# A new fill of the first layer, and biases folded into the weights of the second layer's attention by a shifted norm, in a two-layer kernel on one core

### Which function is being tuned?

```python
mod = (silu(c) @ wmod).reshape(1, 6, 1, -1)
sa, ca, ga, sb, cb, gb = ...           # |ga| and |gb| are kept at 0.25 or more
x = x + ga * attention(layernorm(x) * (1 + ca) + sa)
x = x + gb * ffn(layernorm(x) * (1 + cb) + sb)
```

### What was edited?

- The fill of layer 0: modulation of layer 0 is computed and copied by itself, before that of layer 1; 1+c for layer 0 comes after the first quarter of the norm statistics instead of after all four; the norm, transpose, QKV product and exponent of pairs 0 and 1 run side by side, pair 1 in PSUM banks 6, 2 and 5. Six small extra matmuls (`keep_clock`) stand before pair 0's sum over heads. The steps of the pipeline begin at 0.
- Layer 1's attention: the normalized tokens get 0.25 added (`SHIFT`), so that each row sums to 32. Each bias becomes a constant row spread over the weight matrix (`MIX`, `UNIT` = 1/32), made by one 128x128 matrix product per weight block: `weight_q`, `weight_kv`. The scaling of W1 on ACT, the 16 one-column products of step 0, the bias rows of the last steps, the AB column, the second matmul of `attend` and the transpose of the last matrix are gone. Gate, output gate and output bias rows come from one matmul (`row_vectors`). POOL multiplies WO1 by a gate row once, and computes the shifted norm's offset in one more small operation per tile.

The core of the diff:

```diff
+UNIT = 1.0 / (D * SHIFT)
 FILL = (20, 4, 0, 0)
...
@@ -286,11 +284,19 @@
 
             return [i + k if 0 <= i + k < PAIRS else None for k in (3, 2, 1, 0, -1, -2)]
 
-        STEPS = range(-3, PAIRS + 2)
+        STEPS = range(PAIRS + 2)
 
         def yb(p):
 
             return 3 if p == PAIRS - 1 else 2
+
+        def zb(p):
+
+            return 6 if p == 1 else 0
+
+        def qb(p, j):
+
+            return (2, 5)[j] if p == 1 else j
 
         OUT = (1, 5, 6, 0)
...
# ScalarE
             nc.scalar.activation(SC[:, :], CM[:, :], ACT.Silu).then_inc(S("silu_c"), 1)
-            act.wait_ge(S("mod_ps"), 1)
-            nc.scalar.activation(MOD[:, :, :], B[5][:, 0:12].rearrange("p (l m) -> p l m", l=2), ACT.Copy)\
-                .then_inc(S("mod_sb"), 1)
+            def modulation(l):
+                act.wait_ge(S("mod_ps"), l + 1)
+                nc.scalar.activation(MOD[:, l, :], B[(7, 4)[l]][:, 0:6], ACT.Copy).then_inc(S("mod_sb"), 1)
+
+            modulation(0)
 
             def front_hT(p):
                 act.wait_ge(S("zT_ps"), p + 1)
                 if p == 0:
                     act.wait_ge(S("one_c"), 1)
                     act.wait_ge(S("mod_sb"), 1)
-                nc.scalar.activation(HT[:, p % 2, :], B[0][:, 0:256], ACT.Identity, bias=MOD[:, 0, 0:1],
+                nc.scalar.activation(HT[:, p % 2, :], B[zb(p)][:, 0:256], ACT.Identity, bias=MOD[:, 0, 0:1],
                                      scale=ONEC[:, 0, 0:1]).then_inc(S("hT"), 1)
 
             def front_qkv(p):
...
                 for j in range(2):
-                    nc.scalar.activation(QKV[:, p % 2, j, :], B[j][:, 0:3 * D], ACT.Copy).then_inc(S("qkv_sb"), 1)
+                    nc.scalar.activation(QKV[:, p % 2, j, :], B[qb(p, j)][:, 0:3 * D], ACT.Copy)\
+                        .then_inc(S("qkv_sb"), 1)
 
             def front_exp(p):
...
-            def w1_scale(w):
-
-                nc.scalar.activation(W1s[:, w, :], W1[:, w, :], ACT.Copy, scale=ONEC[:, 1, 0:1])\
-                    .then_inc(S("w1_scaled"), 1)
-
+            def weight_q(h):
+
+                act.wait_ge(S("prep_ps"), 1 + h)
+                for n in range(4):
+                    c = 4 * h + n
+                    nc.scalar.activation(WQT[:, c, :], B[1 + h][:, 128 * n:128 * n + 128], ACT.Identity,
+                                         bias=BQU[:, c:c + 1]).then_inc(S("prep_sb"), 1)
+
+            front_hT(0)
+            front_hT(1)
+            front_qkv(0)
+            front_qkv(1)
+            front_exp(0)
+            modulation(1)
+            front_exp(1)
+            front_hT(2)
+            mid_tvT(0, 0)
+            mid_tvT(0, 1)
+            act.wait_ge(S("gate_ok"), 1)
+            act.wait_ge(S("wd0_in"), 16)
+            nc.scalar.activation(WD0g[:, :], WD0i[:, :], ACT.Identity, scale=GT[:, 0, 1:2]).then_inc(S("wd0_scaled"), 1)
             for i in STEPS:
                 n, f, a, m, b, _ = lead(i)
...
                     act.wait_ge(S("wd0_ps"), 1)
                     nc.scalar.activation(WD0[:, :, :], B[7][:, 0:384].rearrange("p (c d) -> p c d", c=C0),
                                          ACT.Copy, scale=1.0 / (127.0 * 127.0)).then_inc(S("wd0_ok"), 1)
-                    for w in (1, 2):
-                        w1_scale(w)
                 if a is not None:
                     mid_tvT(a, 0)
...
-                if i == -1:
-
-                    act.wait_ge(S("gate_ok"), 1)
-                    act.wait_ge(S("wd0_in"), 16)
-                    nc.scalar.activation(WD0g[:, :], WD0i[:, :], ACT.Identity, scale=GT[:, 0, 1:2])\
-                        .then_inc(S("wd0_scaled"), 1)
-                    act.wait_ge(s_w1, 144)
-                    w1_scale(0)
-                if i == 0:
-
-                    act.wait_ge(S("prep_ps"), 1)
-                    for h in range(2):
-                        nc.scalar.activation(WQT[:, 4 * h:4 * h + 4, 0:128],
-                                             B[5 + h][:, :].rearrange("p (c d) -> p c d", c=4), ACT.Copy)\
-                            .then_inc(S("prep_sb"), 1)
 
...
+                if g == 0:
+                    act.wait_ge(S("bias_ok"), 1)
+                    weight_q(0)
+                    weight_q(1)
+            act.wait_ge(S("a_ps"), 1)
+            nc.scalar.activation(A1[:, 0:512], B[0][:, :], ACT.Copy).then_inc(S("a_sb"), 1)
+            act.wait_ge(S("kv_zero"), 2)
+            for h in range(2):
+                act.wait_ge(S("kv_ps"), h + 1)
+                nc.scalar.activation(KV[0:64, 4 * h:4 * h + 4, 0:64],
+                                     B[(5, 2)[h]][0:64, :].rearrange("p (c k) -> p c k", c=4)[:, :, 0:64], ACT.Copy)\
+                    .then_inc(S("kv_sb_a"), 1)
             act.wait_ge(S("do_ps"), 1)
             nc.scalar.activation(DO[:, 0:4, :], B[0][:, :].rearrange("p (c d) -> p c d", c=4), ACT.Copy)\
                 .then_inc(S("do_sb_a"), 1)
-            act.wait_ge(S("mc_ps"), 1)
-            nc.scalar.activation(MC[:, :], B[4][:, 0:128], ACT.Copy).then_inc(S("mc"), 1)
...
# TensorE
-                    if p >= 1 and j == 0:
-                        pe.wait_ge(S("qkv_sb"), 2 * p)
-                    last = mm(B[0][:, 128 * j:128 * j + 128], Z[:, p % 2, j, :], ident, start=True, stop=True,
+                    if p >= 2 and j == 0:
+                        pe.wait_ge(S("qkv_sb"), 2 * p if p > 2 else 2)
+                    last = mm(B[zb(p)][:, 128 * j:128 * j + 128], Z[:, p % 2, j, :], ident, start=True, stop=True,
                               is_transpose=True)
...
             front(0)
-            pe.wait_ge(S("silu_c"), 1)
-            for l in range(2):
+            front(1)
+
+            def modulation(l):
+                if l == 0:
+                    pe.wait_ge(S("silu_c"), 1)
                 pe.wait_ge(S(f"wmod_in{l}"), 16)
                 for m in range(6):
-                    last = mm(B[5][:, 6 * l + m:6 * l + m + 1], WM[:, l, D * m:D * m + D], SC[:, l:l + 1],
+                    last = mm(B[(7, 4)[l]][:, m:m + 1], WM[:, l, D * m:D * m + D], SC[:, l:l + 1],
                               start=True, stop=True)
-            last.then_inc(S("mod_ps"), 1)
+                last.then_inc(S("mod_ps"), 1)
+
+            modulation(0)
...
-                else:
+                elif p >= 2:
                     pe.wait_ge(S("qkv_sb"), 2 * p)
                 if p >= 3:
                     pe.wait_ge(S("h2T"), p - 2)
                 for j in range(2):
-                    last = mm(B[j][:, 0:3 * D], HT[:, p % 2, 128 * j:128 * j + 128], WQKV0[:, :],
+                    last = mm(B[qb(p, j)][:, 0:3 * D], HT[:, p % 2, 128 * j:128 * j + 128], WQKV0[:, :],
                               start=True, stop=True)
                 last.then_inc(S("qkv_ps"), 1)
 
...
-            def bias_row(n):
+            def weight_q(h):
+
+                if h == 0:
+                    pe.wait_ge(S("h2T"), PAIRS)
+                    pe.wait_ge(S("x2"), PAIRS)
+                for n in range(4):
+                    last = mm(B[1 + h][:, 128 * n:128 * n + 128], W1[:, 0, 512 * h + 128 * n:512 * h + 128 * n + 128],
+                              MIX[:, :], start=True, stop=True)
+                last.then_inc(S("prep_ps"), 1)
+
+            def weight_kv(n):
 
                 if n == 0:
+                    pe.wait_ge(S("mix"), 1)
+                    pe.wait_ge(s_w1, 128)
                     pe.wait_ge(S("qkv_sb"), T)
-                else:
-                    pe.wait_ge(S("brow_sb"), n)
-                mm(B[0][:, :], MOD[:, 1, 0:1].broadcast_to([128, 128]),
-                   W1[:, 1 + n // 2, 512 * (n % 2):512 * (n % 2) + 512], start=True, stop=True)\
-                    .then_inc(S("brow_ps"), 1)
+                if n == 1:
+                    pe.wait_ge(S("x1"), T)
+                if n >= 2:
+                    pe.wait_ge(S("kv_w"), n - 1)
+                mm(B[KB[n % 2]][:, :], MIX[:, :], W1[:, 1 + n // 2, 512 * (n % 2):512 * (n % 2) + 512], start=True, stop=True)\
+                    .then_inc(S("kv_w_ps"), 1)
+
+            def row_vectors():
+
+                pe.wait_ge(S("wd0_ok"), 1)
+                pe.wait_ge(S("diag"), 3)
+                mm(B[7][:, 0:384], ones, DG[:, :, :].rearrange("p k d -> p (k d)"), start=True, stop=True)\
+                    .then_inc(S("rowb_ps"), 1)
 
             def z3T(g):
...
+            def keep_clock(n):
+
+                for _ in range(n):
+                    mm(B[7][:, 0:128], ident, ident, start=True, stop=True)
+
+            front_qkv(0)
+            front_qkv(1)
+            modulation(1)
+            front(2)
+            keep_clock(6)
+            mid_sum_heads(0, 0)
+            mid_sum_heads(0, 1)
+            mid_fold(0, 0)
+            mid_fold(0, 1)
             for i in STEPS:
                 n, f, a, m, b, _ = lead(i)
                 if f is not None:
                     front_qkv(f)
-                if i == 1:
-                    pe.wait_ge(S("prep_sb"), 2)
```

(231 more changed lines are left out.)

54 lines of the change are left out of this document (18 added, 36 removed).

### What did one profiled run look like?

One profiled execution on the slowest core, in us unless ns is written; L12 is line 12 of the kernel. 1 busy time (PEld: TensorE's weight loads), 2 busy tenths in 40 slices (PEclk: granted clock), 3 DMA queues, 4 the chain that ended last, 5 costly groups with the idle time before them and its releaser, 6 DMA issues.

```text
span 306.7 us, 4754 instructions
## 1 busy us (share of the span) xinstructions
PE 246.2 (80%) x1396; PEld 181.5 (59%) x1396; DVE 181.7 (59%) x565; ACT 117.6 (38%) x247; POOL 180.6 (59%) x268
## 2 busy tenths in 40 slices
PE   8557889999999998599997966899989997777500
PEld 3425687887787876488796534467655664444300
DVE  2526851789986883441566579567666664444505
ACT  1043653776674833212107174343434223332100
POOL 2479631589897842534127054777777777777730
PEclk9858955999997999899999598999999999999955
DMA  6998000000000000000000042222121211122177
GB/s 175 373 375 338 3 1 0 0 3 0 2 0 3 0 0 3 0 0 0 2 2 1 0 109 33 51 53 55 52 53 52 53 54 51 52 51 52 49 203 216
DMA packets 17288, 19.33 MB, mean 63 GB/s; under 512 B 2704, under 2 KB 14608, under 8 KB 17008
## 3 DMA queue, kind: packets, MB, share of 16 engines
q1 hardware_dynamic: 14048, 12.90, 13.5%
q0 software_dynamic: 2496, 5.16, 6.6%
q10 hardware_dynamic: 720, 0.98, 0.9%
HBM read 14.36 MB, written 4.67 MB: 62 GB/s over the span
## 4 chain that ended last, share of the span: by engine, by line
PE 46%; POOL 16%; DVE 13%; DMA 9%; issue 9%; ACT 4%; SPq 2%; POOLq 0%; DVEq 0%; ACTq 0%
PE bank L898 5%; PE bank L916 4%; DMA WM<-z_rows,GI 4%; PE bank L606 4%; PE bank L619 4%; PE bank L578 4%; POOL WM L1527 3%; PE bank L556 3%; POOL RS L1377 3%; PE bank L832 3%; DMA X<-x_in_dram 3%; PE bank L815 2%; DMA W1s<-y_rows 2%; DVE ST L963 2%; POOL y_rows L1535 2%
## 5 line engine op out<-in xcount | busy, mean ns | idle before, releaser
L1527 POOL DMA_INDIRECT WM<-z_rows,GI x39 | 37.9, 971 | 15.7 <-issue 8.5
L1535 POOL DMA_INDIRECT y_rows<-W,DI x39 | 38.4, 985 | 12.3 <-issue 9.4
L898 PE MATMUL bank<-WGU,W 128*128 x78 | 39.9, 595 | 0.0
L1322 DVE TENSOR_SCALAR W<-bank,WROW 128x128 f32<-128x128 f32 x39 | 13.7, 351 | 31.1 <-PE bank L916 24.8
L508 ACT ACTIVATE W<-bank 128x256 f32<-128x256 f32 x39 | 15.0, 384 | 42.5 <-PE bank L898 42.5
L916 PE MATMUL bank<-WD1g,A 128*128 x156 | 26.4, 292 | 1.6 <-DVE A L1315 1.5
L916 PEld LDWEIGHTS bank<-WD1g,A 128*128 128x128 f32 x156 | 20.4, 190 | 9.2 <-issue 7.9
L606 PE MATMUL bank<-H2T,WGU 128*128 128x256 f32 x96 | 25.3, 391 | 0.0
L890 PEld LDWEIGHTS bank<-CF,WM 128*128 128x128 f32 x39 | 5.4, 140 | 32.1 <-DMA WM<-z_rows,GI 25.1
L1382 POOL TENSOR_SCALAR NMK<-MV 128x2 f32<-128x2 f32 (+1 forms) x20 | 4.6, 230 | 31.5 <-DVE MV L1032 21.9
L556 PE MATMUL bank<-WQKV,HT 128*128 128x384 f32 x32 | 17.1, 673 | 6.7 <-ACT HT L349 6.7
(11 more groups left out here) (217 smaller groups left out, 569.1 us busy)
## 6 DMA issues: line engine op xcount, KB each, us to landing
WGU<-wgu_dram SPq DMA_DIRECT2D x1, 2048.0 KB, 10.4
W1s<-y_rows SPq DMA_DIRECT2D x6, 256.0 KB, 5.1
z_rows<-Z SPq DMA_DIRECT2D x4, 260.0 KB, 4.9
X<-x_in_dram SPq DMA_DIRECT2D x4, 256.0 KB, 8.5
WD<-wd_dram SPq DMA_DIRECT2D x1, 1024.0 KB, 11.9
out_dram<-X SPq DMA_DIRECT2D x4, 256.0 KB, 2.6
WM<-wmod_dram ACTq DMA_DIRECT2D x2, 384.0 KB, 6.9
WM<-z_rows,GI POOLq DMA_INDIRECT x39, 2.6
```

Of the source, the lines that this page charges most:

```text
L898: mm(B[2 + j % 2][:, :], XT[j % 3], w[:, bass.ds(e * (2 * FE), 2 * FE)], start=True, stop=True)\
L1527: G.indirect_dma_start(GX[j % GATHERS], None, z_dram.ap(), bass.IndirectOffsetOnAxis(GI[:, j:j + 1].bitcast(U32), 0))\
L1535: G.indirect_dma_start(y_dram.ap(), bass.IndirectOffsetOnAxis(DI[:, j:j + 1].bitcast(U32), 0), YX[j % SCATTERS], None).then_inc(S(f"scatte ...
```

### How long did it take before?

| | |
|---|---|
| time, median of 3 runs | 306.99 us (305.12 to 307.06) |
| the profiled execution: its time, its span | 308.56 us, 306.7 us |
| PE busy in the span | 246.2 us (80%) |
| PEld busy | 181.5 us (59%) |
| DVE busy | 181.7 us (59%) |
| ACT busy | 117.6 us (38%) |
| POOL busy | 180.6 us (59%) |
| chain that ended last, by engine | PE 46%, POOL 16%, DVE 13%, DMA 9%, issue 9%, ACT 4% |

### What happened to the run time?

Change in run time: -2.9%.

| | before | changed kernel |
|---|---|---|
| median | 306.40 us (305.12 to 307.06, 4 runs) | 300.25 us (296.68 to 304.81, 4 runs) |
| ratio, 95% interval | | 0.9714 (0.966 to 0.9767) |
| profiled execution: time, span | 308.56 us, 306.7 us | 304.81 us, 303.0 us |

The kernel is faster. The ratio leaves out executions with a lower granted clock, the profiled one of the changed kernel among them, so it is smaller than the quotient of the medians (0.980).

What follows compares the result with a forecast made beforehand. Three stretches were taken as each bound by a chain through engines working in order, not one engine's total. Gains of 2.5 + 7 + 2 + 1 less 2 lost made 10.5 us, so 296.5 us, range 291 to 302.

Steps and rivals of the forecast that it cites:

- the one-column products between the residuals of the first two pairs: Steps 0 and 1: W1s scaling and one-column products, 8.7 us on the chain, replaced by cheaper work; 7 us net gained.
- The fill: Start of layer 0: taking the scale early and starting two pairs together saves about 2.8 us, counted as 2.5.
- GpSimd: POOL: multiplying WO1 once, 2.9 us, plus two small operations of the shifted norm per step; 2 us lost.
- Bias rows: Layer 1: bias rows moved into one step, 1 us gained.
- Layer 1's attention: One-column products (1.68 us), attend's second matmuls and matrix transpose leave the chain, against some delays; 2 us net gained.
- The expert part: Nearly half of the span, claimed to stay as it was.
- The other side: Products only hide a wait, POOL limits every step, weight_q delays token sum: about 310 us; slower by over 1%, chance 0.04.

### Why the time came out near the prediction, though two of its terms did not

The prediction was 296.5 us with a range of 291 to 302; the median was 300.25 us, and the ratio 0.9714 of the kernel before. The direction was right and the time lies in the range: a gain of 10.5 us was forecast, and the medians differ by 6.2 us. That the sum came so near was in part luck: a loss in the fill, forecast as a gain, and a later stretch that wasn't counted stood against two gains that were forecast too small.

- **Main cause: the one-column products between the residuals of the first two pairs (forecast 7 us for this distance; measured 10.5 us).** Sixteen products with a single column held TensorE for 6.6 us just ahead of the QKV product of the next pair. The distance from the residual of the first pair to that of the second was 21.12 us in a pipeline whose steps take 10.8; it is 10.61 after the change. With only these products taken out of the kernel before (its bias columns then hold other numbers), it is 13.09 us and the median falls from 306.11 to 300.84. The forecast took 8.7 us of products and scaling off the chain and put back 1.7 us for what comes instead. Two things were mis-sized. What comes instead, a product of 0.81 us, a copy of 0.56 us and VectorE's small operations, fits in beside other work: the QKV product starts 8.15 us earlier after the first residual (5.43 instead of 13.58 us). And the clock was not counted: in the kernel before TensorE ran at half of its full clock from 41.2 to 52.7 us, through the products and the work behind them; after the change it had the full clock there (1.00 from 45.0 us on), and from the start of the QKV product to the second residual it took 5.18 instead of 7.54 us. The products themselves were so dear in part because of that clock: eight of them took 3.20 us there and 1.68 us at the full clock later in the same execution.
- **The fill (forecast 2.5 us gained; measured 2.8 to 4.7 us lost).** The loss is that of the first residual, at 39.94 and 38.10 us in two profiles, against 35.27 us with the old fill and the same folded biases. The premise was right: the scale came at 11.31 instead of 14.14 us and the first exponent at 18.95 instead of 20.93. The step that failed was "starting two pairs together saves about 2.8 us": it took an early start for an early finish. Engines take their instructions in the order of the program, and the new fill put work of pair 2 in front of pair 0 in two queues. On TensorE the transpose of pair 2 waited for GpSimd until 24.15 us, 6.20 us of idling, with pair 0's sums behind it and behind 2.77 us of extra matmuls, which ran at a granted clock of 0.50. On VectorE the maximum of pair 2 waited until 33.79 us for a QKV product while the operand of the first P2 had been there since 31.5. With the maximum moved behind the first P2, that P2 started at 29.22 instead of 32.6 to 34.5 us, and with TensorE's order mended as well at 25.34 us. Then the first residual came at 32.88 us, 2.4 us ahead of the old fill: the forecast gain was there once nothing stood in front of pair 0. In the times this shows only weakly: 295.33 us with the old fill, 294.11 us with the maximum moved and 293.67 us with both, on two chips, 0.957, 0.966 and 0.960 of the kernel before against 0.971, with intervals that overlap.
- **GpSimd (forecast 2 us lost; measured 1.9 and 3.6 us from the residual of pair 1 to that of pair 5, in two profiles).** The multiplication of the output weights was priced at 2.9 us and took 2.37. It lengthened the step after it, from 10.8 to 13.8 and 13.9 us. With the multiplication moved to a late step, that step took 10.8 us and the whole stretch 44.87 us, against 45.79 us in the kernel before, so the two small operations that the shifted norm adds to each step, part of the same forecast, cost nothing that shows there. About 1.7 us of the longer step goes with a clock drop: with the old fill, and with both queues of the fill mended, the same multiplication left the clock at 1.00 and the step took 12.2 us. That its neighbours slow down may be part of the price: the next scaling of 256 columns on GpSimd took 1.49 us in the long step and 0.73 us where the multiplication was moved. The Trainium skill names such a conflict in "GPSIMD Engine Reference", section "Key points": GpSimd shares its SBUF interfaces with VectorE and contends with VectorE instructions that have two SBUF inputs. The trace agrees: the scaling of 1.49 us started during a VectorE product of two operands in SBUF, that of 0.73 us during a product with one operand in a PSUM bank.
- **Bias rows (forecast 1 us gained; read as 4.4 us).** With the bias rows moved into one step, the way from the residual of pair 5 to that of pair 7 fell from 23.12 to 18.7 us in every profile with the folded biases, and it stayed at 23.14 us where only the one-column products went. That the moved rows caused it is argued and was not isolated.
- **Layer 1's attention (forecast 2 us; read as 1.9 us).** Its one-column products, attend's second matmuls and a transpose went: from layer 0's last residual after its feed-forward part to attention's last, 24.24 us became 22.34 us.
- **What was not counted: the way from attention to the experts.** It was taken as untouched; in the profiled changed kernel it took 38.28 instead of 35.02 us, and in six of eight profiles with the folded biases 37.4 to 38.4 us. Without attend's second matmuls TensorE idles for 3.70 us there, and its granted clock falls from 1.00 to 0.50. In a second execution the clock was back after about 4 us and this stretch took 32.69 us, and the kernel 295.31 us, the best of 12 on that chip. With the gap filled by small matmuls the clock stayed up through it and fell some 6 us later; the stretch took 37.41 us. So the drop in the gap is shown to come from the idling, but filling the gap didn't give the time back. The expert part itself took 110.2 to 112.0 us in all profiles.
- **The other side** (slower, about 310 us, if the products only hid a wait, GpSimd became the limit of every step and the new weight products delayed the token sum) didn't come about. Taking out the products alone shortened the kernel; the first and third steps after the second residual took 10.8 us as before; and attention got shorter.

What brings the clock back early in some executions and late in others stays open; in the two profiled executions of the changed kernel the way to the experts differs by 5.6 us.

### What carries over to other kernels?

An early start of a fill pays only if the oldest piece of work also comes first in every engine's queue: in this kernel work of a later pair that waited for a third engine stood ahead of the first pair's next instruction, and one such inversion in each of two queues ate the whole head start. Look for steps of a pipeline that are twice as long as their neighbours and read what TensorE does there and at which granted clock: products of one column are short in arithmetic and long in the queue, and the work behind them can be slow as well, so a price read from such a step holds two things. Taking work off TensorE can leave it idle long enough to lose its clock, so the stretch behind the removed work has to be read as well.
